# Attention and a four-way sweep on eight cores: the last norm table is made later, and one image's writes are held until other keys have landed

## What was changed

Two things are changed. The statistics of images 11 to 19 and the four steps that make their norm table move from slots -5 to -2 to slots -1 to 6: the statistics of two or three images in each of slots -1 to 2, one step in each of slots 3 to 6. Their two group averages move from `ps_t[0]` to columns 256 and on of `ps_k`, with the waits that this needs, and image 11 is normalised one slot later. And SyncE waits, before the writes of its slot -30 and all that follow, until the keys of query 1 (images 4, 5, 6 and 0) have landed in `kstack`; in slots -30 to -28 stand the writes of image 7's key, image 6's query and image 8's key.

```diff
 for _j, _s in PREP_SLOT.items():
-    G_SLOT[_s], JOB_SLOT[_s + 2], HI_SLOT[_s + 3], LO_SLOT[_s + 4] = _j, *[EARLY_JOBS + _j - EARLY] * 3
+    G_SLOT[_s + (_j == EARLY)], JOB_SLOT[_s + 2], HI_SLOT[_s + 3], LO_SLOT[_s + 4] = _j, *[EARLY_JOBS + _j - EARLY] * 3
@@
-LAST_STAGES = {-5: 0, -4: 1, -3: 2, -2: 3}
-LAST_ROOT_SLOT = -3
+LAST_STATISTICS = {-1: slice(11, 13), 0: slice(13, 15), 1: slice(15, 17), 2: slice(17, 20)}
+LAST_STAGES = {3: 0, 4: 1, 5: 2, 6: 3}
+LAST_AVERAGES = {3: 0, 4: 1}
+LAST_ROOT_SLOT = 5
+LAST_AVERAGE_AT = 256
@@
+SECOND_FIRST_SLOT = -30
@@
         def average_bank(which):
-            return ps_k if which >= Y_TABLE else ps_t[0] if which == 2 else ps_m[M_RING - 1]
+            return ps_k if which >= 2 else ps_m[M_RING - 1]
@@ sync
             for s in range(FIRST_WRITE_SLOT, LAST_SLOT):
 
+                if s == SECOND_FIRST_SLOT:
+
+                    for j in KEYS[1]:
+                        sp.wait_ge(s_ks[j], 32)
@@ vector
-                if s > -5 and s in LAST_STAGES:
+                if s in LAST_STAGES:
                     norm_tables(2, LAST_STAGES[s], TABLES[2], stats, norm)
@@
                 if s == -5:
                     lo_parts(4)
-                    statistics(range(EARLY, N))
-                    norm_tables(2, LAST_STAGES[s], TABLES[2], stats, norm)
+                if s in LAST_STATISTICS:
+                    statistics(range(N)[LAST_STATISTICS[s]])
@@ tensor, max_rows_product
+                if p == 1:
+                    pe.wait_ge(s_veps, len(TABLES))
@@ tensor, slot -4
                     max_rows_product(0, s)
                     pe.wait_ge(s_lo, 4)
-                    group_average(2, 0, TABLES[2])
@@ tensor, slot 0
                         pe.wait_ge(s_lo, 5)
-                        pe.wait_ge(s_norm, len(TABLES))
@@ tensor
-                if s == -4:
-                    group_average(2, 1, TABLES[2])
+                if s in LAST_AVERAGES:
+                    pe.wait_ge(s_lo, 7)
+                    group_average(2, LAST_AVERAGES[s], TABLES[2])
```

More of the change, by code:

```diff
@@ L401, in average_bank, with average_at @@
         def average_bank(which):
-            return ps_k if which >= Y_TABLE else ps_t[0] if which == 2 else ps_m[M_RING - 1]
+            return ps_k if which >= 2 else ps_m[M_RING - 1]
+        def average_at(which):
+            return LAST_AVERAGE_AT if which == 2 else 0
         def g_of(j):
@@ L765, in norm_tables @@
                 bank = average_bank(which)
-                avg_both, avg_var = bank[:, 0:n], bank[:, 32:32 + n]
+                at = average_at(which)
+                avg_both, avg_var = bank[:, at:at + n], bank[:, at + 32:at + 32 + n]
                 if stage == 0:
@@ L990, in group_average @@
                 pe.wait_ge((s_mean, s_var)[k], which + 1)
-                mm(average_bank(which)[:, 32 * k:32 * k + n], cst[:, AVG:AVG + 128], work[:, k, images],
+                at = average_at(which) + 32 * k
+                mm(average_bank(which)[:, at:at + n], cst[:, AVG:AVG + 128], work[:, k, images],
                    start=True, stop=True).then_inc(s_avg, 1)
```

## What the kernel has to compute

```python
x = x + attention(group_norm(x), w_in, b_in, w_out, b_out)   # 104 images, 128 channels, 16x16
x = x + sweeps(group_norm(x), w_down, w_up, w_right, w_left) # 4 directions, 15 steps each

# attention: each image asks the 3 or 4 neighbouring images of its sphere, 4 heads of 32
q = xt @ wq.T + bq
k = xt[:, idx].reshape(B, T, Kn * L, c) @ wk.T + bk
v = xt[:, idx].reshape(B, T, Kn * L, c) @ wv.T + bv
attn = softmax(q @ k / sqrt(32) + key_bias)
out = (attn @ v) @ w_out.T + b_out

# group_norm: 32 groups of 4 channels, mean and variance over a group and all positions
(g - m) / sqrt(s + 1e-5)
```

## The kernel as it stood

| | before |
|---|---|
| median of 3 runs | 403.48 us (402.64 to 438.72) |
| the profiled execution | 403.69 us |
| its span, slowest core (others) | 401.9 us (399.5 to 401.3) |
| PE busy | 384.6 us (96%) |
| DVE busy | 309.6 us (77%) |
| ACT busy | 153.1 us (38%) |
| POOL busy | 185.3 us (46%) |
| share of the end's chain | PE 80%, DVE 9%, DMA 5% |

### One profiled run, no edit

One profiled execution on the slowest core, in us unless ns is written; L12 is line 12 of the kernel. 1 busy time (PEld: TensorE's weight loads), 2 busy tenths in 40 slices (PEclk: granted clock), 3 DMA queues, 4 the chain that ended last, 5 costly groups with the idle time before them and its releaser, 6 DMA issues.

```text
span 401.9 us, 13020 instructions; the slowest of 8 cores (399.5 to 401.9 us)
## 1 busy us (share of the span) xinstructions
PE 384.6 (96%) x5480; PEld 307.4 (76%) x5480; DVE 309.6 (77%) x869; ACT 153.1 (38%) x325; POOL 185.3 (46%) x165
## 2 busy tenths in 40 slices
PE   7995999999999999999999998999999989999996
PEld 3564967767777777678676645999999989999996
DVE  3899877888887887887989986666666666666665
ACT  1782366656665675566456676100000000000000
POOL 8400085894998999699595000122111111104442
PEclk9999699999999999999999999999999999999999
DMA  7469638333134123123100004000000000000111
GB/s 171 157 156 205 182 103 248 100 107 120 42 95 130 44 67 106 42 75 100 40 2 2 3 2 176 3 4 3 2 4 3 3 2 3 3 4 20 51 50 59
DMA packets 14341, 27.04 MB, mean 67 GB/s; under 512 B 1690, under 2 KB 10090, under 8 KB 14154
## 3 DMA queue, kind: packets, MB, share of 16 engines
q1 hardware_dynamic: 14246, 26.19, 23.2%
q10 hardware_dynamic: 36, 0.02, 0.0%
HBM read 16.78 MB, written 9.31 MB: 65 GB/s over the span
## 4 chain that ended last, share of the span: by engine, by line
PE 80%; DVE 9%; DMA 5%; ACT 2%; issue 2%; SPq 1%; DVEq 0%
PE ps_t L1221 14%; PE ps_t L1017 12%; PE ps_m L1221 12%; PE ps_m L1003 11%; PE ps_o L1221 10%; PE ps_o L1147 10%; PE ps_o L1042 3%; DMA kstack<-parts_of_k_and_q 2%; DVE row_max L800 2%; PE ps_k L1078 2%; PE ps_o L1163 2%; DMA parts_of_k_and_q<-parts 1%; DMA cst<-small_dram 1%; DVE sums L519 1%; DVE recip L880 1%
## 5 line engine op out<-in xcount | busy, mean ns | idle before, releaser
L800 DVE TENSOR_REDUCE row_max<-ps_m 128x1 f32<-128x512 f32 x208 | 122.1, 636 | 27.0 <-PE ps_m L1003 26.6
L705 ACT ACTIVATE probs<-ps_t 128x512 f32<-128x512 f32 x177 | 96.3, 595 | 65.5 <-PE ps_t L1017 63.0
L519 POOL TENSOR_TENSOR sums<-sums,probs 128x1024 f32<-128x1024 f32 x36 | 85.6, 2378 | 5.2
L1003 PE MATMUL ps_m<-kstack,qstack 96*128 96x256 f32 x384 | 82.9, 298 | 1.8 <-DMA kstack<-parts_of_k_and_q 1.5
L1017 PE MATMUL ps_t<-qstack,kstack 98*128 98x256 f32 x354 | 80.8, 311 | 0.6 <-ACT probs L705 0.2
L519 POOL TENSOR_TENSOR sums<-probs 128x1024 f32<-128x1024 f32 x22 | 52.2, 2374 | 57.6 <-ACT probs L705 57.5
L1017 PEld LDWEIGHTS ps_t<-qstack,kstack 98*128 98x128 f32 x354 | 55.1, 189 | 19.6 <-issue 10.8
L616 POOL COPY state<-before 128x104 f32<-128x104 f32 x44 | 12.2, 276 | 125.2 <-DVE before L967 125.2
L1003 PEld LDWEIGHTS ps_m<-kstack,qstack 96*128 96x128 f32 x384 | 61.7, 196 | 5.2 <-DVE row_max L800 2.2
L1147 PE MATMUL ps_o<-probs,v 128*32 128x256 f32 x768 | 51.9, 385 | 0.0
L1221 PE MATMUL ps_o<-before,w_pairs 128*64 128x91 f32 x960 | 47.7, 241 | 0.0
(11 more groups left out here) (139 smaller groups left out, 456.6 us busy)
## 6 DMA issues: line engine op xcount, KB each, us to landing
parts_of_k_and_q<-parts SPq DMA_DIRECT2D x29, 256.0 KB, 3.4
kstack<-parts_of_k_and_q SPq DMA_DIRECT2D x17, 256.0 KB, 3.7
qstack<-parts_of_k_and_q SPq DMA_DIRECT2D x12, 256.0 KB, 3.3
kstack<-parts_of_k_and_q SPq DMA_DIRECT2D x17, 128.0 KB, 3.8
x_all<-x_dram SPq DMA_DIRECT2D x4, 512.0 KB, 8.6
w_later<-sweep_dram SPq DMA_DIRECT2D x1, 1728.0 KB, 8.0
qstack<-parts_of_k_and_q SPq DMA_DIRECT2D x12, 128.0 KB, 2.8
out_dram<-out_cols SPq DMA_DIRECT2D x3, 416.0 KB, 2.4
```

The costliest lines, as they stand in the source:

```text
L519: engine.tensor_tensor(sums[:, place, :], first, probs[:, tile % P_RING, :], ALU.add).then_inc(s_add[adder], 1)
L705: nc.scalar.activation(probs[:, n % P_RING, 512 * half:512 * half + 512], score_bank(2 * n + half)[0][:, :], ACT.Exp, scale=SCALE).then_in ...
L800: vec.tensor_reduce(row_max[:, p % 2, w, half:half + 1], ps_m[m % M_RING][:, 0:n * L], AX.X, ALU.max).then_inc(s_mr, 1)
L1003: last = mm(ps_m[m % M_RING][:, L * k:L * k + L], qstack[0:PARTS, p % Q_RING, h, 128 * qt:128 * qt + 128], kstack[0:PARTS, PLACE[j], h, :] ...
```

## A guess before measuring

TensorE was taken to wait for query 1's keys, then to bound what follows: 403.5 - 3.0 (keys) - 1.3 (clock) + 1.5 (VectorE delay) = 400.7 us; predicted 400.5 us, range 397.4 to 403.3 us.

## Measured

Run time went up by 2.1%.

| | before | after |
|---|---|---|
| median time of the compared runs | 403.06 us (402.64 and 403.48) | 411.39 us (411.08 to 412.01) |
| ratio after/before, 95% interval | | 1.0209 (1.0172 to 1.0247) |
| span, slowest core (others) | 401.9 us (399.5 to 401.3) | 409.6 us (406.4 to 409.0) |
| PE busy | 384.6 us | 389.4 us |
| DVE busy | 309.6 us | 312.0 us |

The kernel is slower by 2.1%. In the profiled executions seven of the eight cores took 7 to 9 us more, and core 0 took 4.5 us more.

The account below looks back on a forecast made before the run.

Parts of the forecast that it names:

- Held writes let the keys land 3.0 us earlier: Before query 1's row scores: with three writes (0.77 MB) held back, keys land near 37 us and TensorE starts 3.0 us earlier.
- With a shorter gap the clock holds, worth 1.3 us: Behind TensorE's gap, in four slots to about 47 us: the clock stays up instead of halving, gaining about 1.3 us.
- VectorE takes on 5.2 us, of which 1.5 us reach TensorE: Slots -1 to 6: statistics and thirteen small steps add 5.2 us to VectorE; 2.8 us are free, TensorE is delayed 1.5 us.
- a gap of 2 us: TensorE's idle time before query 1's row scores, expected to be 2 us in place of 5, with the clock then holding.
- The strongest way to the other side: The clock falls anyway and 5.2 us delay VectorE's row maxima, which TensorE's banks wait for: 405.7 us; no own chance given.

## Afterwards

### Why the prediction was wrong

The main cause of the slowdown is the table's new place: with the table moved and no writes held, the median core took 407.65 us, against 408.1 with both changes and 400.15 before. The table's first step falls beside GpSimd's long additions, and one small VectorE operation of nine columns, 0.17 us before, is held up to 2.34 us by a GpSimd addition that started just ahead of it. TensorE waits behind it for 3.0 us, and the stop brings its clock down to half for the next 7 to 10 us. When GpSimd's addition was merely put behind that step, 3.95 of the lost 7.95 us came back (median core 404.15 us), and the clock stayed up on seven of the eight cores. The other 4.0 us stayed: they are the cost of the table's statistics, steps and averages in their new slots, with the waits for them.

The forecast was 400.5 us (its sum gives 400.7) and the kernel took 411.4. Of the 10.7 us between sum and time, 4.3 are two gains that did not come, and the rest is the step that turned the sign: a cost of 1.5 us that measured 8.0 on the median core. Point by point:

- *Held writes let the keys land 3.0 us earlier.* Wrong. From issue to landing the last key load took a median of 6.8 us before, 6.4 us with both changes, and 6.2 us with the table moved and the writes not held. With the held writes alone the median core took 400.25 us, the same as before. The step took DMA engines that were busy for DMA engines that limited the loads. With the writes gone they moved less (163 GB/s in place of 223 from 32 to 40 us), and the loads were no sooner done. What did set the loads' time was not tested.
- *With a shorter gap the clock holds, worth 1.3 us.* The condition was not met: TensorE's gap ahead of query 1's row scores stayed at 3.5 to 4.8 us on the eight cores (3.7 to 5.2 before, with one group average inside), and on the slowest core the clock was 0.54 between 40 and 47 us, against 0.52. The step failed with the first. What a gap of 2 us would do was not seen: the shortest gap in any trace, 2.7 us on one core with the table moved and the writes not held, was followed by half clock too.
- *VectorE takes on 5.2 us, of which 1.5 us reach TensorE.* This is the term that turned the sign. VectorE's added work was right in amount (3.0 us of statistics and thirteen steps of 0.17 us), but its cost was read from busy shares, and the costs came as waits. They come to 7.95 us: 3.95 us for the hold-up by GpSimd and the clock behind it; 1.4 us for the statistics (by taking them back out as well; put alone into the kernel before they cost 1.5 us); and the 2.6 us that are left for the steps, averages and waits in slots 3 to 6, where TensorE stops three times for up to 0.87 us. This last part was not taken apart further.
- *The strongest way to the other side: the clock falls all the same and all 5.2 us delay the row maxima, 405.7 us.* Its sign was right and its mechanism only half: the clock did fall there, as before, but nothing was gained ahead of it, and the loss was in good part one held-up operation and a second fall of the clock that no sentence foresaw.

How the 3.95 us divide is best read from one stretch, from TensorE's first product of probabilities and values (`ps_o<-probs,v`) to its third group of row-sum products (`ps_o<-sums,ones`). It took 22.8 us on every core before. With the change it took 29.5 to 29.7 us on the three cores where the half clock behind the stop lasted about 7 us, and 30.2 to 30.7 us on the five where it lasted about 10 us. With GpSimd's addition behind the step it took 26.3 us on seven cores, and 27.4 us on the eighth, where the clock fell for about 7 us all the same. So the hold-up costs 2.2 us (29.6 against 27.4, with half clock equally long), 7 us of half clock cost 1.1 us, and 10 us of it 1.7 to 2.2 us. With the hold-up left as it was, and constant matmuls in the stop so that the clock stayed at 1.00, the stretch took 28.5 us on all eight cores, and the median core got 1.95 us back.

The Trainium skill bears on the hold-up. The Trainium skill's page "SBUF — State Buffer", section "SBUF: two separate sides", says that VectorE and GpSimd share one pair of SBUF ports as an exclusive lock for a whole instruction, which a VectorE operation with two SBUF inputs needs against a GpSimd operation that reads SBUF. By that rule the trace agrees, for the operations held up and for those that were not: the ones held up (2.34, 2.35, 1.33 and 0.94 us) have two SBUF inputs each and end within 0.04 us of GpSimd's addition, and the row maxima out of PSUM (0.68 us each for 512 columns, beside GpSimd's additions and without them) and the statistics with one input (0.41 us each, likewise) ran unhindered.

On the clock, the Trainium skill's page "TensorE: Matmul & The Clock Gate", section "HAM oscillation — how this bites in real kernels", describes matmul groups that start at half rate after a wait. The trace agrees, in one case that this change made: a stop of 3.04 us, a clock of 1.00 before it, and 0.50 from 57 to 66 us. But the length of the stop alone does not tell: with GpSimd's addition put behind the step, a stop of 0.86 us was followed by half clock on one core of eight and by full clock on the other seven.

### What to carry to other kernels

A small operation costs what it waits for, not its own length: before moving a 0.2 us step, look at what GpSimd runs beside it, and whether the step has two inputs in SBUF while GpSimd reads there, and put a chain's small steps where the other engine is idle or order the two by hand. Where TensorE waits for such a chain in the middle of full work, count the clock behind the stop too; here it cost 1.1 to 2.2 us, against 2.2 us for the hold-up. And before holding transfers back, ask whether removing bytes shortens the transfer waited for: busy DMA engines alone don't say so.

### What the runs showed that was not expected

- A VectorE operation of 128x9 with both inputs in SBUF took 0.17 us alone and 0.38 to 2.35 us when it met a GpSimd addition of 128x1024 (2.37 us): it ended within 0.04 us of that addition.
- On the slowest core a stop of 3.04 us of TensorE was followed by half clock for 10 us (56.6 to 66.9 us); on three other cores, with stops as long, it lasted about 7 us. With GpSimd's addition behind the step, three stops of 0.84 to 0.87 us, with some 2.6 and 4.7 us between them, left the clock at 1.00 on seven cores, and on the eighth it fell behind the first stop, of 0.86 us. With eight constant matmuls filling all but 0.69 us of the long stop it stayed at 1.00 on all eight.
- 1.88 us of "issue" in the chain ahead of TensorE's first row score were the rest of a wait for loads. The chain showed the fourth of six loads, which landed at 37.85 us; the last landed at 39.4 us, and the two engines that waited for it went on at 39.55 and 39.72 us. The DMA engines had moved 45 GB/s from 38 to 39 us and nothing from 39 to 40.
